# Query/key weights behind twelve input pieces at the head of a layer-norm and gated matmul kernel

## What was changed

The loads of query/key pieces 1 to 4 wait until x 11 has landed (QK_WAIT) instead of x 5; x 10 and x 22 are no longer held, x 12 is held until query/key piece 3 and x 16 until piece 6. With this come other lists: who takes statistics and normalises, the order of the staircase, the places of joins and warm-up matmuls, a split of ScalarE's statistics around its two small operations of each tile (IN_FRONT, INSIDE), the tiles where VectorE transposes ahead of the moments (TURN_FIRST), and the low-rank weights behind tile 7 instead of 6. The sums themselves are the same.

```diff
--- before.py
+++ after.py
@@ -36,14 +36,21 @@
 
 
 MASKS_BEHIND = [0, 0, 0, 0, 0, 0, 0, 0, 0, 1, 1, 2, 2, 1, 1, 0]
-HELD_BACK = {10: 3, 12: 5, 22: 6}
+HELD_BACK = {12: 3, 16: 6}
 SUMS_IN = [0, 0, 0, 0, 0, 0, 0, 0, 0, 0, 1, 1, 2, 2, 1, 1]
-ON_POOL = [2, 3, 2, 3, 3, 3, 3, 3, 3, 3, 3, 2, 3, 3, 3, 2]
-ON_ACT = [2, 2, 2, 2, 2, 2, 2, 2, 2, 1, 2, 2, 2, 2, 2, 1]
-STAIR = [(0, 0, 4), (1, 0, 4), (0, 4, 5), (1, 4, 5), (0, 5, 6), (1, 5, 6), (0, 6, 7), (1, 6, 7), (0, 7, 8), (1, 7, 8), (2, 0, 8), (3, 0, 8)]
-JOINED_BEFORE = {(0, 0): [0], (0, 1): [1], (0, 7): [2], (2, 4): [3], (3, 1): [4], (4, 2): [5], (4, 7): [6], (5, 5): [7], (6, 5): [8], (7, 4): [9], (8, 5): [10], (9, 4): [11], (10, 3): [12], (11, 5): [13], (12, 5): [14], (13, 7): [15]}
-WARM_BEFORE = {(0, 7): 12, (2, 0): 12, (3, 0): 12, (4, 7): 12}
-H_PARTS_BEHIND = [0, 0, 0, 0, 0, 0, 0, 0, 2, 2, 1, 1, 1, 1, 0, 0]
+ON_POOL = [2, 3, 2, 3, 3, 2, 3, 3, 3, 3, 3, 2, 3, 3, 3, 2]
+ON_ACT = [1, 2, 2, 2, 1, 1, 2, 2, 1, 1, 2, 2, 2, 1, 2, 1]
+STAIR = [(0, 0, 4), (1, 0, 4), (0, 4, 5), (1, 4, 5), (0, 5, 6), (1, 5, 6), (1, 6, 7), (0, 6, 7), (0, 7, 8), (2, 0, 8), (1, 7, 8), (3, 0, 8)]
+JOINED_BEFORE = {(0, 0): [0, 1], (1, 6): [2], (2, 4): [3], (3, 0): [4], (3, 7): [5], (4, 5): [6], (5, 5): [7], (6, 5): [8], (7, 6): [9], (8, 7): [10], (9, 4): [11], (10, 4): [12], (11, 5): [13], (12, 5): [14], (13, 7): [15]}
+WARM_BEFORE = {(0, 7): 12, (3, 0): 12, (4, 7): 8, (6, 4): 8}
+IN_FRONT = [1, 0, 0, 0, 0, 1, 0, 0, 0, 1, 1, 1, 0, 1, 0]
+INSIDE = [1, 0, 0, 0, 1, 1, 1, 0, 1, 1, 1, 1, 1, 2, 1]
+TURN_FIRST = [0, 1, 1, 1, 0, 0, 0, 0, 0, 0, 0, 0, 0, 0, 0, 0]
+QK_SPLIT = 5
+QK_WAIT = [0, 11, 0, 0, 0, 0, 0, 0]
+WH_BEHIND = 7
+H_OUT_BEHIND = (11, 15)
+H_PARTS_BEHIND = [0, 0, 0, 0, 0, 0, 0, 0, 2, 2, 1, 1, 0, 1, 1, 0]
 Q_STEP = [5, 6, 7, 8, 9, 9, 10, 11, 12, 13, 14]
 V_STEP = [6, 7, 8, 9, 10, 11, 12, 13, 14, 15]
 
@@ -377,13 +384,13 @@
             def bmt_load(c):
                 g.dma_start(bmt_c(c), BmT_d[c]).then_inc(S["bt%d" % (c % 2)], 16)
 
-            qk_load(0)
-            g.wait_ge(S["st%d" % SLOT["x", 5]], 16)
-            squares(0)
-            for i in range(1, 5):
-                qk_load(i)
-            normalise(0)
-            for i in range(5, 8):
+            for i in range(8):
+                if i == 1:
+                    squares(0)
+                if i == QK_SPLIT:
+                    normalise(0)
+                if QK_WAIT[i]:
+                    g.wait_ge(S["st%d" % SLOT["x", QK_WAIT[i]]], 16)
                 qk_load(i)
             m = 0
             for r in range(1, NT):
@@ -392,7 +399,7 @@
                     halve_mask(m)
                     m += 1
                 normalise(r)
-                if r == 6:
+                if r == WH_BEHIND:
                     for i in range(0, 2):
                         wh_load(i)
             g.wait_ge(S["c_ld"], 48)
@@ -457,23 +464,24 @@
             a.activation(sd_t, qm_sb.ap()[:, 0:4], AF.Sqrt, bias=0.0, scale=1.0)\
                 .then_inc(S["a_sq"], 1)
             own_stats(0, range(ON_ACT[0]))
-            own_stats(1, (0,))
             for r in range(NT):
+                if r + 1 < NT:
+                    own_stats(r + 1, range(IN_FRONT[r]))
                 a.wait_ge(S["p_m"], r + 1)
                 a.activation(m2s, pairs2(st_ps(r))[:, 0, :], AF.Square).then_inc(S["a_m2"], 1)
                 a.wait_ge(S["v_var"], r + 1)
                 a.activation(sd_t, var_t, AF.Sqrt, bias=0.0, scale=1.0).then_inc(S["a_sq"], 1)
-                if r >= 4 and r + 1 < NT:
-                    own_stats(r + 1, (0,))
+                if r + 1 < NT:
+                    own_stats(r + 1, range(IN_FRONT[r], INSIDE[r]))
                 for ti in range(len(Q_STEP)):
                     if Q_STEP[ti] == r:
                         scores_q(ti)
                 normalise(r)
                 if r + 1 < NT:
-                    own_stats(r + 1, range(0 if 0 < r < 4 else 1, ON_ACT[r + 1]))
-                if r == 11:
+                    own_stats(r + 1, range(INSIDE[r], ON_ACT[r + 1]))
+                if r == H_OUT_BEHIND[0]:
                     h_out(0)
-                if r == 15:
+                if r == H_OUT_BEHIND[1]:
                     h_out(1)
 
             def res_load(j):
@@ -626,10 +634,10 @@
 
             m = 0
             for r in range(NT):
-                if 1 <= r <= 3:
+                if r and TURN_FIRST[r]:
                     turn(r - 1)
                 moments(r)
-                if r > 3:
+                if r and not TURN_FIRST[r]:
                     turn(r - 1)
                 for ti in range(len(V_STEP)):
                     if V_STEP[ti] == r:
@@ -700,7 +708,7 @@
                         t.wait_ge(S["v_post"], ti - 4)
                 if piece == 4:
                     t.wait_ge(S["v_x"], 4 * ti + 4)
-                if ti == 0:
+                if ti <= 1:
                     t.wait_ge(S["qw%d" % piece], 16)
                 for b in range(4 * piece, 4 * piece + 4):
                     mm = t.matmul(bank(ti % 5), xn[:, ti, b, :], wqk[:, b, :],
```

## The program it belongs to

```python
xn = layernorm(x)                                  # x: (8, 2048, 4096), per row, no gain or bias
bm = mask.reshape(128, 32, 128, 32).sum(axis=(1, 3)) > 0      # blocks of 32 x 32
w  = weight * bm                                   # spread over its blocks
attn = xn @ w.T + bias
q = (xn @ Wq.T).reshape(B, S, 8, 32)
k = (xn @ Wk.T).reshape(B, S, 8, 32)
g = softmax((q * k).sum(-1) / sqrt(32), axis=-1)   # 8 gates per row
h = einsum('bsi,eri->bser', xn, A)                 # 8 x 16 low-rank features
ffn = xn @ W.T + b + einsum('bse,bser,eor->bso', g, h, Bm)
out = x + attn + ffn
```

## The kernel as it stood

| what | before |
|---|---|
| time, median of 3 runs | 1122.12 us (1122.06 to 1122.24) |
| the profiled execution's own time | 1122.4 us |
| its span (slowest core, core 6) | 1120.9 us |
| spans of the eight cores | 1118.0 to 1120.9 us |
| TensorE busy | 1073.8 us (96%) |
| VectorE busy | 659.5 us (59%) |
| ScalarE, GpSimd busy | 111.3, 95.6 us |
| granted TensorE clock, core 6 | 0.992 |
| DMA | 309.43 MB, mean 276 GB/s |

### Its profile

How to read it: one execution, slowest core, us unless ns; L and a number is a source line. 1 busy time by engine, 2 the same in 40 slices (tenths; PEclk the granted TensorE clock), 3 DMA queues, 4 the chain that set the end, 5 groups by cost and what they waited for, 6 DMA issues and landing times.

```text
span 1120.9 us, 14704 instructions; the slowest of 8 cores (1118.0 to 1120.9 us)
## 1 busy us (share of the span) xinstructions
PE 1073.8 (96%) x4976; PEld 488.7 (44%) x4976; DVE 659.5 (59%) x781; ACT 111.3 (10%) x196; POOL 95.6 (9%) x115
## 2 busy tenths in 40 slices
PE   0788999999999999999999999999999999999998
PEld 0343444444444444444444444444444444444443
DVE  2368777766666666666666666666555555444111
ACT  4377761000000000000000000000000000000000
POOL 2246771000000000000000000000000000000000
PEclk9889999999999999999999999999999999999999
DMA  8999777989999999999999999999999998675211
GB/s 234 230 335 285 261 231 219 294 279 326 333 312 326 324 325 311 327 322 317 316 327 321 319 320 322 315 320 317 324 310 296 292 304 271 218 225 184 75 38 38
DMA packets 104618, 309.43 MB, mean 276 GB/s; under 512 B 12000, under 2 KB 13152, under 8 KB 104544
## 3 DMA queue, kind: packets, MB, share of 16 engines
q1 hardware_dynamic: 64944, 235.01, 65.3%
q10 hardware_dynamic: 37008, 67.19, 18.4%
q0 software_dynamic: 2592, 6.29, 3.5%
HBM read 281.18 MB, written 33.55 MB: 281 GB/s over the span
## 4 chain that ended last, share of the span: by engine, by line
PE 91%; DMA 4%; issue 1%; POOL 1%; DVE 1%; ACT 1%; SPq 0%; DVEq 0%; ACTq 0%; POOLq 0%
PE PS L758 79%; PE PS L706 7%; PE PS L772 2%; PE PS L724 2%; DMA STG<-xs 1%; DMA XN<-xs 1%; DMA WR<-wqk 1%; POOL R L363 1%; DVE XN L543 1%; SPq L317 0%; PE PS L692 0%; ACT R L437 0%; ACT WH L423 0%; PE PS L735 0%; ACT WH L427 0%
## 5 line engine op out<-in xcount | busy, mean ns | idle before, releaser
L758 PE MATMUL PS<-XN,WR 128*128 128x512 bf16 x4096 | 904.8, 379 | 0.0
L758 PEld LDWEIGHTS PS<-XN,WR 128*128 128x128 bf16 x4096 | 400.7, 98 | 481.2
L584 DVE TENSOR_TENSOR STG<-STG,BME 128x1024 f32<-128x1024 f32 x127 | 155.2, 1222 | 94.4 <-DMA STG<-wa 93.6
L600 DVE TENSOR_TENSOR WR<-STG 128x1024 bf16<-128x1024 f32 x126 | 154.3, 1225 | 79.9 <-DMA STG<-wf 71.7
L568 DVE TENSOR_REDUCE MS<-STG 128x32 bf16<-128x1024 int32 (+1 forms) x122 | 146.2, 1201 | 18.6 <-DMA STG<-mask 16.9
L706 PE MATMUL PS<-WR,XN 128*128 128x512 bf16 x512 | 125.2, 403 | 13.7 <-DVE XN L543 12.6
L617 DVE SCALAR_TENSOR_TENSOR R<-PS,BIAS,R 128x512 f32<-128x512 f32 x70 | 52.3, 747 | 100.8 <-PE PS L772 100.8
L617 DVE SCALAR_TENSOR_TENSOR XR<-PS,BIAS,XR 128x512 f32<-128x512 f32 x58 | 43.3, 747 | 84.8 <-PE PS L772 84.8
L706 PEld LDWEIGHTS PS<-WR,XN 128*128 128x128 bf16 x512 | 52.3, 105 | 78.8 <-issue 30.3
L378 POOL DMA_DIRECT2D R<-BmT x8 | 4.3, 538 | 709.1 <-PE PS L772 678.7
L543 DVE STREAM_TRANSPOSE XN<-R 128x512 f32<-128x512 f32 x64 | 40.7, 684 | 15.9 <-POOL R L363 8.4
(11 more groups left out here) (66 smaller groups left out, 231.5 us busy)
## 6 DMA issues: line engine op xcount, KB each, us to landing
STG<-wa SPq DMA_DIRECT2D x127, 512.0 KB, 9.1
STG<-wf SPq DMA_DIRECT2D x126, 512.0 KB, 10.7
STG<-mask SPq DMA_DIRECT2D x122, 512.0 KB, 11.0
R<-xr ACTq DMA_DIRECT2D x70, 256.0 KB, 8.8
out<-R ACTq DMA_DIRECT2D x70, 256.0 KB, 7.5
XN<-xs SPq DMA_DIRECT2D x32, 512.0 KB, 15.7
XR<-xr ACTq DMA_DIRECT2D x58, 256.0 KB, 9.0
out<-XR ACTq DMA_DIRECT2D x58, 256.0 KB, 7.6
```

Source lines behind the costliest of these rows:

```text
L584: v.tensor_tensor(w4, w4, bass.AP(blk_on.tensor, blk_on.offset, [list(blk_on.ap[0]), [1, 32], [0, 32]]), op=ALU.mult).then_inc(S["v_mul"], 1)
L600: v.tensor_tensor(WR.ap()[:, (u % RING) * 1024:(u % RING + 1) * 1024], stage(("w", u)), stage(("W", u)), op=ALU.add)\
L758: mm = t.matmul(out_bank(j).rearrange("p (t k) -> p t k", t=4), WR.ap()[:, at:at + 128], xn[:, 4 * g:4 * g + 4, 8 * v + b, :], start=(v == ...
```

## A guess before measuring

TensorE was taken to set the end, hardly waiting from about 112 us and starved before. Terms -8.9 (idle filled), -2.5 (later joins), +3.6 (later start) and +3.0 (last piece) gave -4.8 us, or 1117.3 us, range 1109 to 1124.

## Measured

Change in run time: -0.23%.

The changed kernel took 1119.65 us, median of 21 runs, against 1122.11 us before in the same rounds: ratio 0.9977, 95% interval 0.997 to 0.9984, so 2.5 us or 0.2% faster. Its profiled execution took 1121.48 us with a span of 1119.9 us, near the upper end of its runs with an undisturbed clock (1118.1 to 1121.54 us); the spans of its eight cores reach from 1113.5 to 1119.9 us, where those before lay between 1118.0 and 1120.9 us.

A forecast was written before the change was run, and what follows sets the result against it.

The forecast's parts named there:

- the later joins: Later joins of the head: new statistics split and shifted joins shorten their waits, the largest 2.93 us; counted as -2.5 us.
- the idle time at the head "nearly all filled": TensorE, 51.76 to 69.66 us: tiles 2 and 3 ready when the staircase ends, so 8.9 us nearly all filled.
- the later start: Head: TensorE starts tile 0 near 38 us instead of 26; sixteen matmuls made before 35 us come later, +3.6 us.
- the later last piece of the weights: Head loads: the last query/key piece shares queues with x 12 to 15 and lands some 3 us later, +3.0 us.
- The main stage keeps what the head gives: Main stage: TensorE stays the limit there, so the head's gain of 4.8 us is kept.
- The rival named in the prediction: Tiles 4 to 8: statistics keep old times, later start delays first joins, 1125 us; slower by over 0.2% given 0.19.

## Looking back

### Why the prediction was right in direction and wrong in its reason

- **The outcome.** Forecast were 1117.3 us, 4.8 us less than before, and a range of 1109 to 1124. The kernel took 1119.65 us, 2.5 us less. Direction and range held, the size was half of the forecast, and the main reason given, that three tiles loaded ahead fill TensorE's idle time at the head, was wrong. The sign is in part luck: the head lost time where it was to win some, and the later joins, a smaller term of the sum, won twice what was put down for them.
- **The main cause.** What made the kernel faster is that the loop of statistics and joins runs faster once it has started, by the new lists and not by the new order of the loads. From join 2 to join 10 it took 66.0 us in place of 69.4 (medians over the cores), and TensorE made 236 query/key matmuls in that time in place of 220, which is 3.5 us more of work. The waits of TensorE between 84 and 130 us fell from 6.5 to 1.8 us on the slowest core. The changed kernel with the load order of before kept the gain whole, at 1118.98 us, ratio 0.9969 to the kernel before. Two parts of the lists are each needed: with five joins back at their old places it took 1122.65 us (ratio 1.0002), with the old division of statistics and normalising 1121.47 us (0.9994). The later loads of the low-rank weights gave the kernel before some 0.9 us by themselves. These pieces add up to more than the gain, so they work through each other. What the new order of the first tiles and the moved warm-up matmuls add was not tried.
- **The step that failed: the idle time at the head "nearly all filled".** The sum took 8.9 us off for idle time between join 2 and join 4 and put 3.6 and 3.0 us on for the later start and the later last piece of the weights, 2.3 us of gain in all. Measured at join 6, the slowest core had lost 1.7 us: the same time, 88.2 us, with eight matmuls fewer done. Of the idle time 1.3 us was filled on that core: between join 2 and join 4, 9.8 us before and 8.5 us after went on something other than query/key matmuls, and TensorE's waits in it were 4.9 and 5.0 us. The new load order alone, in the kernel before, made it 5.4 us slower (1128.62 us, ratio 1.0048).
- **Why the idle time stayed.** The prediction let the last piece of the weights land 3 us later. On core 1 TensorE got past piece 6 at 46.72 us before and at 55.18 us after, 8.5 us later; on the slowest core it waited for the last piece until 59.67 us, and before it had used it at 51.76 us without a wait. TensorE works in program order, so having tiles 2 and 3 loaded early helps nothing while the matmuls ahead of theirs wait for a piece of the weights. And loaded is not ready: tile 2 had landed by 28.4 us, but VectorE took its moments only from 46.86 us on, and its join came at 53.50 us. A late head is kept to the end: with the load order alone every later join was late by about 6 us, and the main stage by 5.6.
- **The later start: the size held, the reason did not.** The prediction had TensorE start near 38 us, when the first weights would land, at a price of 3.6 us. It started at 39.4 us and was 3.7 us behind at join 2, but what it waited for was another chain. GpSimd stood in the wait for x 11 and only then normalised tile 0, at 31.08 us in place of 22.06; the transposes, the moments of tile 1 and join 1 followed 9.0 us late. That the number fits is luck.
- **What was not seen: the empty queues.** The estimate let the loads run on without a break. After x 11 landed, nothing was in any queue until GpSimd had seen it and issued piece 1; the DMA engines were idle for 4.3 us in sum between 26 and 32 us. With the wait put at x 8, so that the pieces enter the queue behind x 11 in time, the kernel took 1117.64 us, ratio 0.9954 to the kernel before, against 0.9977 for the change as it was. That is some 2.6 us less, and it holds both effects, the queues kept full and tile 0 normalised earlier. Join 10 came 3.9 us earlier and the main stage 2.7; the rest is given back from join 11 on, where on core 1 ScalarE waited 3.4 and 1.7 us for x pieces. The Trainium skill, page "DMA: Bandwidth & Descriptors", section "Anatomy of one DMA — SWDGE (gpsimd) path", gives a fixed cost of about 2.0 us to each load on this path and puts most of it behind the last byte. In this trace 2.1 us passed ahead of the first byte on the slowest core, from the start of the issue at 28.91 us to about 31.0 us, and 1.1 to 2.6 us on the eight, so here the measurement decides.
- **The later joins: right, but mis-sized.** The term was 2.5 us. The waits there shrank by 4.7 us on the slowest core, and the lead between join 6 and join 10 grew by 5.1 us, the eight matmuls counted in. Behind the longest of the old waits, 2.93 us, the clock had also fallen: the next 32 matmuls took 8.75 us, where they take 6.9 us at full clock.
- **The tail: not in the sum.** The slowest core gave away 2.6 us between join 10 and the main stage. Join 15 came 1.91 us late behind its last x piece, for which VectorE waited 1.24 us, and the next twelve matmuls took 4.64 us instead of 2.9. On the other cores join 15 waited 0.7 us at most; in the median the main stage starts 3.0 us earlier, on the slowest core 0.8. As the time is that of the slowest core, part of the gain depends on how evenly the loads reach eight cores. This is read from one execution of each kernel, that of the changed kernel near the upper end of its runs (1121.48 us), and was not tried by itself.
- **The main stage keeps what the head gives: held.** In all eight traced executions the time was 919.5 to 919.8 us more than the start of the main stage on the last core.
- **The rival named in the prediction**, that the statistics of tiles 4 to 8, paced by joins in TensorE's own order, keep their old times and a late start makes it 1125 us, was half true. The loop is indeed paced by these joins and passes a late start on; but the new lists changed its pace, and so the result was not slower.

### What to carry to other kernels

When one engine's program order holds both the heavy work and the small step that starts the next tile, the place of that small step sets the pace of the whole loop: read the loop's period between two such steps, with the work done by then, before moving any load. Holding a load until another has landed empties the queue for the time that issue and first bytes take, so let the wait name an earlier piece (here three places earlier gave 0.23%), and look at what else stands behind that wait on the engine that issues the load. And of a change with a name, test the rest without its namesake.

### What the runs showed of the hardware

- Between the landing of one load and the first bytes of the next, issued by GpSimd on that signal, no DMA engine of core 6 moved anything for about 3.0 us (28.0 to 31.0 us), on top of a run-out from 26.5 us on. The other cores had the gap too, some of them up to 2.8 us earlier. From the start of the issue to the first bytes 1.1 to 2.6 us passed on the eight cores.
- A wait of TensorE can cost more than its length. On core 1 of the kernel with the wait at x 8, TensorE stood from 124.2 to 126.4 us; then the granted clock read 0.50 from 128 to 130 us, the lower of its two levels, 1.2 GHz, and 16 matmuls took 5.30 instead of 3.61 us, so a wait of 2.1 us cost 3.8. On core 6 of the kernel after, the clock stayed at 1.00 behind the wait of 1.84 us at join 6. The Trainium skill, page "TensorE: Matmul & The Clock Gate", section "Part 1: The HAM clock gate (the "warmup" mystery)", says that the throttled state is the default and that activity lifts it. This trace agrees: the clock fell behind the stand and, with TensorE at work, read 0.70 from 130 to 132 us and 1.00 from 132 us on.
- The eight cores reached the main stage within 2.7 us of each other before and within 6.4 us after, with the same program, in one execution of each.
